# A two-layer mixture of experts around attention: routing work of the first layer reordered around the start of its expert loop

### Which function is being tuned?

```python
# x: (4, 1024, 128) float32; E = 8 experts, hidden width 512, the best 2 experts of each token
def ffn(x, Wr, br, W1, b1, W2, b2):
    scores = einsum('bsd,de->bse', x, Wr) + br
    _, topk_idx = top_k(scores, 2)
    indicator = one_hot(topk_idx, 8).sum(-2)
    weights = softmax(where(indicator > 0, scores, -inf))
    out = 0
    for i in range(8):
        xi = x * indicator[..., i:i + 1]
        h = relu(einsum('bsd,dh->bsh', xi, W1[i]) + b1[i])
        out = out + (einsum('bsh,hd->bsd', h, W2[i]) + b2[i]) * weights[..., i:i + 1]
    return out

x = x + 0.5 * ffn(layernorm(x))
x = x + attention(layernorm(x))          # 16 heads of 8, RMS norm on q and k
x = x + 0.5 * ffn(layernorm(x))
```

### What was edited?

The third group's `plan` is done by VectorE in block 7, ahead of step 0, and its `assign` in step 0; before, they were in steps 2 and 3. The scores of the last group's first two quads (eight tiles) are computed before the third group's `count`; before, they followed it. The last group's `pick` is split over steps 0 and 1 (before: both in step 0), and its `count` and `place` move from step 1 to step 2. The filling matmuls ahead of step 0 go from two to four.

```diff
+WARM = 4
...
     blocks = [turn(A.quads) + router(A.quads) + turn(B.quads[:1]) + pick(A.ph), places(A),
               turn(B.quads[1:]) + router(B.quads), pick(B.ph), places(B), plan(B),
-              turn(C.quads) + router(C.quads) + pick(C.ph) + places(C),
-              turn(last.quads[:2]) + router(last.quads[:1]) + turn(last.quads[2:]) + router(last.quads[1:])]
+              turn(C.quads) + router(C.quads) + pick(C.ph) + turn(last.quads[:2]) + router(last.quads[:2]) + places(C),
+              turn(last.quads[2:]) + router(last.quads[2:]) + plan(C)[:1]]
     ahead = len(blocks)
     r = SECOND[2].quads[0]
-    beside = [[pick(last.ph), places(last), plan(C)[:1], plan(C)[1:], [], plan(last)[:1], plan(last)[1:],
+    beside = [[plan(C)[1:] + pick(last.ph)[:1], pick(last.ph)[1:], places(last), [], [], plan(last)[:1], plan(last)[1:],
                [("gates", 0, None), ("gates", 1, None)], [("gates", 2, None), ("gates", 3, None)]],
...
             pe.wait_ge(scattered[1], FIRST[1].scattered)
-            for _ in range(2):
+            for _ in range(WARM):
                 pe.matmul(bank[6][:, 0:ST], ident[:, :], warm, start=True, stop=True)
             experts(0)
```

More of the change, by code:

```diff
@@ L1690, in _ @@
             warm = w_rows[:, 0:2, :].rearrange("p a d -> p (a d)")
-            pe.wait_ge(scattered[1], FIRST[1].scattered)
-            for _ in range(2):
+            for _ in range(WARM):
                 pe.matmul(bank[6][:, 0:ST], ident[:, :], warm, start=True, stop=True)
```

### Where does the old version spend its time?

One profiled execution on the slowest core, in us unless ns is written; L12 is line 12 of the kernel. 1 busy time (PEld: TensorE's weight loads), 2 busy tenths in 40 slices (PEclk: granted clock), 3 DMA queues, 4 the chain that ended last, 5 costly groups with the idle time before them and its releaser, 6 DMA issues.

```text
span 923.4 us, 16494 instructions
## 1 busy us (share of the span) xinstructions
PE 798.5 (86%) x5453; PEld 425.0 (46%) x5453; DVE 462.0 (50%) x1737; ACT 751.5 (81%) x1028; POOL 334.1 (36%) x403
## 2 busy tenths in 40 slices
PE   4398899978778988999888998999889889999994
PEld 3287788857522222222222222232112168888883
DVE  7845622475565575523554645434542457522355
ACT  3346788846289999999999999999999947888883
POOL 2777776444610120001210002100570434775453
PEclk9998999999989999999999999999999979999998
DMA  8623332312011000000000000005111012432443
GB/s 239 146 82 87 108 104 77 106 40 71 7 48 46 1 1 1 2 1 1 2 1 2 1 1 2 2 12 172 36 53 30 28 38 61 115 106 78 154 117 109
DMA packets 65098, 52.78 MB, mean 57 GB/s; under 512 B 7846, under 2 KB 58839, under 8 KB 65008
## 3 DMA queue, kind: packets, MB, share of 16 engines
q1 hardware_dynamic: 55920, 34.73, 13.7%
q0 software_dynamic: 9088, 16.94, 5.7%
HBM read 29.56 MB, written 23.90 MB: 58 GB/s over the span
## 4 chain that ended last, share of the span: by engine, by line
PE 46%; ACT 25%; DVE 13%; issue 12%; DMA 1%; POOL 1%; SPq 1%; ACTq 0%; POOLq 0%; DVEq 0%
ACT arena L1416 25%; PE psum L1497 12%; PE psum L1512 11%; PE psum L1612 8%; PE psum L1598 3%; PE psum L1531 3%; PE psum L1476 2%; PE psum L1574 2%; PE psum L1485 1%; PE psum L1542 1%; POOL chosen_y L814 1%; PE psum L1569 1%; PE psum L1537 1%; DMA xs<-sorted_x 1%; DVE X L1039 1%
## 5 line engine op out<-in xcount | busy, mean ns | idle before, releaser
L1416 ACT ACTIVATE arena<-psum 128x1024 f32<-128x1024 f32 x512 | 473.5, 1134 | 17.9 <-PE psum L1598 17.6
L1612 PE MATMUL psum<-arena,V 128*16 128x512 f32 x2048 | 271.2, 602 | 5.0 <-DVE oT L1088 4.4
L806 POOL DMA_INDIRECT sorted_x<-XN,dest x128 | 123.8, 967 | 145.6 <-DVE dest L967 108.4
L1389 ACT ACTIVATE arena<-psum,arena 128x256 f32<-128x256 f32 x312 | 138.3, 473 | 39.2 <-PE psum L1497 38.6
L1497 PE MATMUL psum<-arena 128*128 128x256 f32 x624 | 153.1, 390 | 0.7 <-DVE arena L1056 0.6
L1512 PE MATMUL psum<-arena 128*128 128x256 f32 x624 | 152.5, 388 | 0.0
L1598 PE MATMUL psum<-weights 32*128 32x512 f16 x1024 | 101.8, 388 | 50.0 <-ACT arena L1416 44.0
L814 POOL DMA_INDIRECT chosen_y<-own,y_at x108 | 105.7, 978 | 84.4 <-DVE own L1063 60.2
L1497 PEld LDWEIGHTS psum<-arena 128*128 128x128 f32 x624 | 115.8, 196 | 15.8 <-issue 1.5
L1512 PEld LDWEIGHTS psum<-arena 128*128 128x128 f32 x624 | 116.4, 196 | 14.5
L1598 PEld LDWEIGHTS psum<-weights 32*128 32x128 f16 x1024 | 26.0, 91 | 194.2 <-ACT arena L1416 168.4
(11 more groups left out here) (176 smaller groups left out, 750.0 us busy)
## 6 DMA issues: line engine op xcount, KB each, us to landing
xs<-sorted_x SPq DMA_DIRECT2D x78, 130.0 KB, 2.2
weights<-in_L_ffn_W_dram SPq DMA_DIRECT2D x2, 2048.0 KB, 9.0
weights<-in_L_ffn_W_dram SPq DMA_DIRECT2D x16, 256.0 KB, 6.6
weights<-chosen_y SPq DMA_DIRECT2D x4, 1024.0 KB, 5.4
sorted_x<-zeros SPq DMA_DIRECT2D x23, 130.0 KB, 2.3
X<-in_L_attn_x_dram SPq DMA_DIRECT2D x8, 256.0 KB, 4.6
sorted_x<-XN,dest POOLq DMA_INDIRECT x128, 2.3
weights<-chosen_y SPq DMA_DIRECT2D x1, 2048.0 KB, 8.2
```

Source lines behind the costliest of these rows:

```text
L806: pool.indirect_dma_start(xs_dram, bass.IndirectOffsetOnAxis(ap=dest[:, k, i:i + 1], axis=0), XN[:, i, :], None).then_inc(scattered[G.g], 16)
L1389: act.activation(hid[:, N % 2, c, :], bank[c][:, 0:ST], ACT.Relu, bias=wbuf[:, N % 2, B1_AT + c:B1_AT + c + 1]).then_inc(relu_done, 1)
L1416: act.activation(probs[:, u % PSLOTS, :], psum[:, at:at + 2, :].rearrange("p b n -> p (b n)"), ACT.Exp, scale=UNSCALE).then_inc(exp_done, 1)
L1612: mm = pe.matmul(bank[6][32 * j:32 * j + VW, :], V[:, b % 2, c, 4 * g + j, :], probs[:, u % PSLOTS, j % 2 * 512:(j % 2 + 1) * 512], start= ...
```

### What were the times without the change?

| | before |
|---|---|
| time, median of 3 runs | 924.78 us (923.19 to 926.7) |
| profiled execution, its own time | 925.3 us |
| profiled execution, span | 923.4 us |
| mean granted TensorE clock | 0.977 |
| TensorE matmul, busy | 798.5 us (86%) |
| ScalarE, busy | 751.5 us (81%) |
| VectorE, busy | 462.0 us (50%) |
| GpSimd, busy | 334.1 us (36%) |
| chain that ended last, by engine | PE 46%, ACT 25%, DVE 13%, issue 12%, the rest 4% |

### What was predicted before the run?

The first layer's expert loop was taken as bound by TensorE, except for its stall before step 5; a gain of 5.7 + 0.5 + 1.5 - 0.5 = 7.2 us gave 917.5 us, range 914 to 922.

### Did it help?

The edit saved 0.81% of the run time.

| | before | changed |
|---|---|---|
| time, median of 7 runs each | 925.7 us (923.19 to 927.22) | 918.61 us (915.43 to 919.8) |
| ratio, 95% interval | | 0.9919 [0.9901, 0.9938] |
| profiled execution, span | 923.4 us | 916.8 us |
| mean granted TensorE clock | 0.977 | 0.98 |
| TensorE / ScalarE / VectorE / GpSimd busy | 798.5 / 751.5 / 462.0 / 334.1 us | 796.6 / 751.4 / 462.1 / 335.1 us |

The change makes the kernel 7.1 us faster (925.70 - 918.61), 0.8%. No engine has less work to do: the busy times move by at most 2 us, so the gain is idle time and slow matmuls.

What follows compares the result with a forecast made beforehand.

Steps and rivals of the forecast that it cites:

- The main cause: Before step 5, first layer's expert loop: TensorE's stall goes, 5.7 us, plus about 0.5 us on the small transposes.
- The slow matmuls: Behind the idle time before step 5: matmuls of 3.62 and 2.42 us return to 1.89 each, counted within the 5.7 us.
- The scatter as the next gate: Step 5's load: the third group's scatter releases it, slipping about 1 us; rows there at about 77 us.
- The start: Before step 0: plan adds about 4 us, routers end about 3 us earlier; four filling matmuls gain 1 to 2 us.
- What is given back: Last group's scatter, before step 13: starts about 2 us later, ends near 103 us; 0.5 us taken off the gain.
- The rival: Scatter slips 4 us or more, or step 0 waits for the plan: stalls at steps 5 and 13, about 925 us.

### Why was the prediction right, and which of its terms were off?

**The main cause.** The changed kernel is 7.1 us faster (918.61 us against 925.70), most of it because TensorE no longer stands still before step 5 of the first expert loop. The prediction said so: the load of step 5's rows was released by the end of the third group's plan (its assign), not by its scatter, and the plan could be had much earlier; its end moved from 80.20 to 61.67 us. It put the stall at 3.47 us of idle plus the matmuls that ran slow after it, 5.7 us, and 0.5 us on small transposes, 6.2 in all. Between the outputs of steps 3 and 4, 10.43 us passed before and 4.11 in the changed kernel, 6.32 less. Together with a start that came 1.93 us earlier this makes the 8.25 us by which step 4's output was ahead. With the plan's move alone the same 6.32 us went. With the assign alone put back in step 3 of the changed kernel, an idle time of 2.47 us, a group of matmuls of 3.51 us instead of 1.89 and 4.4 us between the two outputs came back, and the kernel took 922.05 us.

**The slow matmuls are part of the stall's price.** Before, eight matmuls right behind it took 3.62 us and the next eight 2.42, against 1.89 at full speed. The windows of the kernel before show the granted clock over those stretches (stretch, length, busy times, clock, DMA share, GB/s):

```profile
79.80:83.80 4.00, 0.53 (x4) 0.51 (x4) 0.51 (x3) 1.38 (x2) 3.08 (x4) 0.76 0.34 89
83.80:87.40 3.60, 3.60 (x11) 2.77 (x10) 0.56 (x2) 0.00 (x0) 2.68 (x4) 0.50 0.64 149
```

TensorE was nearly idle for 3.5 us, and the clock then stood at 0.50, that is 1.2 of 2.4 GHz, while it was busy without a break; 2.26 us of the 6.3 are this. The Trainium skill, "TensorE: Matmul & The Clock Gate", Part 1, says that the throttled clock is the array's default state and that activity releases it; by that rule an idle time costs more than its own length, and the trace agrees.

**The scatter as the next gate, right and with little to spare.** The prediction had the third group's scatter slip by about 1 us and its rows arrive at about 77 us, when TensorE asks for them. The last of these scatters started at 70.89 us against 69.99. SyncE's wait for it ended at about 73.5 us, step 5's load was issued at 74.26, with a median of 2.3 us from issue to landing over the loads around it, and TensorE turned the rows at 77.73 without a wait: some 1.2 us of slack. The Trainium skill, "DMA: Bandwidth & Descriptors", section "Anatomy of one DMA", puts a fixed cost of about 2.0 us on a GpSimd DMA, mostly the receipt of the last write; here the 128 scatters have a median of 2.3 us from issue to landing, and the one at 70.89 us took about 2.6.

**The start, a term that was nearly met by other steps than the ones named.** The prediction held that the loop would begin about when it did before, since a plan of 4 us was added and the routers ended 3 us earlier, and that two more filling matmuls would speed up step 0's first group by 1 to 2 us. It overlooked that VectorE had been idle for 2.26 us just before step 0's rows, into which about half of the plan fits. The routers ended 3.2 us earlier (52.3 against 55.5 us), the plan took 4.2 us, and the first matmuls of step 0 began 1.18 us earlier, at 58.00. The first group stayed slow (3.43 us against 3.62); the second took 1.89 instead of 2.98. Of the 2.42 us won by then 0.5 were lost again, since step 1's first matmuls now waited for ScalarE and then took 1.97 us. At step 3 the lead was 1.93 us, against 1.5 forecast, so that the size came out is partly luck. With two filling matmuls instead of four step 3 came at 77.64 us against 77.51, so the fills are not shown to matter.

**What each of the two parts is worth.** The plan's move alone made step 4's output 4.26 us early: 6.32 us won at the stall less 2.06 lost at the start, where TensorE waited 3.23 us for VectorE. The kernel took 922.44 us (ratio 0.9975). The routers' new order alone made it 3.94 us early, 3.06 of it at the start, with the stall left in place, and the kernel took 921.41 us (ratio 0.9963). The sum, 8.2 us, is what the whole change gives at step 4, 8.25, and the two ratios multiplied give 0.9938, against 0.9937 for the changed kernel with two filling matmuls; so neither part needs the other for its gain. The agreement at step 4 hides two differences that offset each other. Behind step 3 the routers' order alone also took 0.88 us off, as only one group of matmuls there was slow, which is no gain once the stall is gone. And the earlier routers make room on VectorE, so that the plan costs less: it put off step 0's first matmuls by 0.98 us beside the new order (57.74 us against 56.76, both with two filling matmuls), and by 2.44 without it (61.62 against 59.18).

**What is given back.** The prediction took 0.5 us off for the last group, whose scatter starts later. That scatter ended 2.1 us later (104.13 us against 102.01; forecast near 103), step 13's load went out at 106.99 and its rows were turned at 112.08 without a wait, so the lead only went from 8.25 to 8.12 us between steps 4 and 12. The forecast sum of 7.2 us agrees with the 7.1 measured, but not term by term: at step 12 the change is worth 8.1 us. In the profiled execution 1.5 us of that are lost later, net. The largest loss is 1.5 us in one stretch of attention, 16.00 us long against 14.46, where the granted clock was 0.89 instead of 1.00 for the same 120 matmuls. The changed kernel with two fills took 14.46 us over that stretch and lost 1.30 us in an earlier one, at a clock of 0.91. Where the clock falls differs between executions, and the mean clock of the runs before and after the change lies in the same range (0.975 to 0.983 and 0.976 to 0.982), so that the change has a part in this loss is not shown. That the sum came so near to the median is therefore in part luck; the runs of the changed kernel spread over 915.43 to 919.8 us.

**The rival.** The way to no gain was a scatter 4 us late or a step 0 held up by the plan, and a stall at steps 5 and 13 behind it. A step 0 held up is real: it cost the plan's move alone 2.06 us at the start, but the stall at step 5 did not come back. For the scatter, 1.2 us of slack on top of a slip of 0.90 give an estimate: a slip of little over 2 us, and not 4, would have made TensorE wait again. It was not tried how the time moves when the scatter slips further, nor was the later place of the last group's choice and count taken back by itself.

### What carries over to other kernels?

When a load waits for two things, look at which of them ended last and how much earlier the other was done: here a plan and assign of 7 us of small VectorE instructions ended at 80.2 us, and moving them removed 3.5 us of idle and another 2.3 to 2.8 us that TensorE lost to a fallen clock. Before moving work ahead of a loop's first step, find out what else can be moved to make room there: the plan's move held up step 0 by 2.44 us alone, and by 0.98 us beside the earlier routers. And follow the lead through the whole trace by an instruction that each step has once: it shows both where a gain is made and what is lost later for other reasons.

### What did the runs show of the hardware that I had not expected?

- Step 0's matmuls ran at two speeds with the same granted clock in the records. In the changed kernel, and in the changed kernel with the assign late, whose TensorE instructions are the same up to there, the first group took 3.43 us in one profile and 1.89 us in the other, and the windows from 57.70 to 61.20 us show a granted clock of 1.00 in both. A matmul's own duration is the better witness there. The Trainium skill, "TensorE: Matmul & The Clock Gate", Part 1, also has the moment of the change to full speed varying from run to run; here step 3's output came 1.8 us earlier in the profile with the fast groups.
- TensorE was busy for all of the 7.0 us from 50 to 57 us in the kernel before and then idle for 0.85 us, and the following group of eight still took 3.62 us.
- A fall of the clock in attention came at places that differ between executions, and cost 1.5 us in one stretch of the changed kernel's profile, a fifth of this change's gain, and 0.75 us in another. It does not always cost time: in the kernel before, a window of 18.00 us shows 0.91 where the changed kernel has 1.00, and the block of attention in it took 17.60 us against 17.54.
- The clock also fell behind an idle time of 2.47 us: with the assign put back in step 3, it stood at 0.52 in the 3.4 us of matmuls that followed.
